# Reordering the first pair and the last two groups of a vision tower with a mixture-of-experts layer, and the end of its last loop

**Profiler page.** How to read it: one execution, slowest core, us unless ns; L and a number is a source line. 1 busy time by engine, 2 the same in 40 slices (tenths; PEclk the granted TensorE clock), 3 DMA queues, 4 the chain that set the end, 5 groups by cost and what they waited for, 6 DMA issues and landing times.

```text
span 265.6 us, 5730 instructions
## 1 busy us (share of the span) xinstructions
PE 232.0 (87%) x2288; PEld 206.5 (78%) x2288; DVE 142.3 (54%) x377; ACT 91.1 (34%) x248; POOL 88.5 (33%) x95
## 2 busy tenths in 40 slices
PE   8988989799999899899899799997999999999500
PEld 8886888679887788779799789876898898984200
DVE  0057844787835788546874975452766232332105
ACT  0838662435533327441333222104333233322100
POOL 5026001265002492021743105027466455422110
PEclk9999999999999999799999999999999999999955
DMA  7703698005101015001000001437998699910135
GB/s 262 317 2 118 246 424 344 2 0 191 48 2 27 0 15 225 2 0 25 2 0 2 0 2 28 120 97 245 353 381 301 180 321 386 380 36 17 33 112 191
DMA packets 13378, 36.13 MB, mean 136 GB/s; under 512 B 1924, under 2 KB 6100, under 8 KB 13092
## 3 DMA queue, kind: packets, MB, share of 16 engines
q1 hardware_dynamic: 10420, 30.82, 32.2%
q0 software_dynamic: 1776, 3.25, 3.9%
q10 hardware_dynamic: 1152, 1.65, 1.7%
HBM read 32.13 MB, written 3.59 MB: 134 GB/s over the span
## 4 chain that ended last, share of the span: by engine, by line
PE 58%; DVE 14%; issue 12%; POOL 6%; DMA 5%; ACT 4%; POOLq 0%; SPq 0%; ACTq 0%; DVEq 0%
PE banks L1518 7%; PE banks L1585 6%; PE banks L1388 6%; PE banks L1726 5%; POOL parts L669 3%; PE banks L1535 3%; PE banks L1758 3%; PE banks L1605 3%; PE banks L1720 3%; PE banks L1410 2%; PE banks L1467 2%; PE banks L1415 2%; PE banks L1423 2%; PE banks L1367 2%; DMA patches<-parts 2%
## 5 line engine op out<-in xcount | busy, mean ns | idle before, releaser
L669 POOL DMA_INDIRECT parts<-front,entry_rows x18 | 19.0, 1058 | 32.1 <-DVE front L1317 31.8
L1518 PE MATMUL banks<-experts,front 96*96 96x208 f32 x160 | 29.5, 339 | 0.0
L1518 PEld LDWEIGHTS banks<-experts,front 96*96 96x96 f32 x160 | 25.7, 163 | 2.2 <-DVE logits L1131 0.3
L612 POOL TENSOR_TENSOR experts<-experts 96x416 f32<-96x416 f32 x20 | 21.2, 1068 | 17.8 <-DVE experts L1077 17.8
L1726 PE MATMUL banks<-probs_by_key,experts 128*128 128x112 f32 x192 | 25.5, 282 | 0.0
L1726 PEld LDWEIGHTS banks<-probs_by_key,experts 128*128 128x128 f32 x192 | 22.6, 191 | 1.7
L1077 DVE TENSOR_TENSOR experts<-banks,constants 96x416 f32<-96x416 f32 x40 | 21.3, 581 | 4.3 <-PE banks L1518 3.7
L566 POOL TENSOR_TENSOR rstd_a<-variance_a,constants 128x2 f32<-128x2 f32 (+1 forms) x8 | 6.9, 862 | 47.3 <-DVE variance_a L954 32.7
L663 POOL DMA_INDIRECT front<-moe_in,entry_rows x19 | 18.1, 953 | 11.9 <-issue 5.3
L1306 DVE TENSOR_TENSOR probs_by_key<-banks,probs_by_key 128x112 f32<-128x112 f32 x48 | 10.6, 269 | 20.4 <-ACT probs_by_key L898 17.7
L898 ACT ACTIVATE probs_by_key<-banks 128x112 f32<-128x112 f32 x48 | 11.4, 264 | 29.0 <-PE banks L1726 29.0
(11 more groups left out here) (213 smaller groups left out, 445.7 us busy)
## 6 DMA issues: line engine op xcount, KB each, us to landing
experts<-wgu SPq DMA_DIRECT2D x16, 576.0 KB, 6.1
experts<-wgu SPq DMA_DIRECT2D x6, 768.0 KB, 6.1
experts<-wdn SPq DMA_DIRECT2D x16, 288.0 KB, 5.1
patches<-xp SPq DMA_DIRECT2D x6, 384.0 KB, 5.6
experts<-wdn SPq DMA_DIRECT2D x1, 2304.0 KB, 13.1
front<-fw SPq DMA_DIRECT2D x1, 1840.0 KB, 6.9
front<-fw SPq DMA_DIRECT2D x1, 776.0 KB, 9.0
attended<-xp SPq DMA_DIRECT2D x2, 384.0 KB, 7.7
```

Source lines behind the costliest of these rows:

```text
L612: pool.tensor_tensor(to, w.tmp[:, n % 2, :, 0], w.tmp[:, n % 2, :, 1], ALU.add).then_inc(rope_add, 1)
L669: pool.indirect_dma_start(parts, bass.IndirectOffsetOnAxis(ent_rows[rows_of(j), 1, j:j + 1], 0), xy[rows_of(j), j * D:j * D + D], None).th ...
L1518: last = mm(w.ps[(2, 3, 0)[n % 3]][0:C, CT * e:CT * e + CT], wqk2[:, k, (n + 4) % 5, e, :], real(w.fTb, k), start=(k == 0), stop=(k == 1))
```

**Timings so far.**

- median of 3 runs: 267.78 us
- profiled execution: time, span: 267.6 us, 265.6 us
- PE busy, weight loads busy: 232.0 us (87%), 206.5 us
- DVE, ACT, POOL busy: 142.3, 91.1, 88.5 us
- mean granted TensorE clock: 0.968

**Reference program.**

```python
h = patches(x) @ W + b + pos;  h = concat([cls_tok, h])          # 832 tokens x 192
h = h + attn1(layernorm(h))       # 12 heads of 16, causal, biases
y = layernorm(h)
a = y + attention(rms_norm(y, norm1_w), w_qkv, w_out)   # rope, 12 query heads, 3 key heads of 64
logits = rms_norm(a, norm2_w) @ w_router                # 16 experts
vals, idx = top_k(softmax(logits), 2);  vals /= vals.sum()
moe = sum_e combine[:, e] * ((silu(x @ gate[e]) * (x @ up[e])) @ down[e])
out = h + a + moe
```

**Change tried.** Five things move. The first patch tile and the embedding weights are loaded in halves that alternate, the rest of the constants waits for the first halves, and 13 matmuls on zeros stand ahead of the first patches instead of 19; the matmul that makes the base of the embedding follows the first patch tile and uses another bank. For the first pair, TensorE and ACT no longer go through `lead`: the turn of group 1 (a2) comes between values and queries of group 0, and group 0 is taken ahead in a5 to a8; DVE and POOL keep `lead`. `keep_busy` ahead of b1(0) drops from 9 to 4. For groups 2 and 3, b1(3) moves into b2(2), the logits of group 2 (b3) into b2(3), softmax and weighing of group 2 on DVE into the rotation of group 3, and b4(2), b5(2) ahead of b3(3); two runs of 4 and 8 `keep_busy` there are dropped. In the shared tiles TensorE and DVE test `used == j` ahead of `used > j`. Only ACT keeps its form there.

```diff
--- before.py
+++ after.py
@@ -62,7 +62,7 @@
     _C[_name] = (_n, _w)
     _n += _w
 NCONST = _n
-NFIRST = _C["mask1"][0]
+NFIRST = _C["head_of_row"][0]
 
 
 _F = {}
...
@@ -467,8 +468,13 @@
                 a, b = _F[name][0], sum(_F[last])
                 sp.dma_start(front[:, a:b], fw[:, a:b]).then_inc(done, 16)
 
-            load_x(0)
-            load_front("bcls", "wpatch", patch_w_in)
+            a, b = _F["bcls"][0], sum(_F["wpatch"])
+            for n in range(2):
+                cols = slice(n * PK * 64, (n + 1) * PK * 64)
+                sp.dma_start(patches(0)[:, cols], xp[0][:, cols]).then_inc(begin_in[n], 16)
+                half = b - PK * D // 2
+                cols = slice(half, b) if n else slice(a, half)
+                sp.dma_start(front[:, cols], fw[:, cols]).then_inc(begin_in[n], 16)
             load_x(1)
             load_x(2)
             load_x(3)
@@ -705,10 +711,10 @@
         def _(act):
 
             act.dma_start(ct[:, 0:NFIRST], cst[:, 0:NFIRST]).then_inc(first_in, 16)
+            act.wait_ge(begin_in[0], 32)
             act.dma_start(ct[:, NFIRST:], cst[:, NFIRST:]).then_inc(consts_in, 16)
 
             act.wait_ge(first_in, 16)
-            act.wait_ge(consts_in, 16)
             for g in range(2):
                 act.activation(A[g].q1_all[C:128].rearrange("p c (i q) -> p (c i) q", q=32),
                                eye[C:128, C:128].unsqueeze(1).to_broadcast([32, 2 * GI, 32]), ACT.Copy)
...
@@ -741,6 +745,7 @@
                     act.activation(w.k1[:, c].rearrange("p i k -> p (i k)"), w.ps[2][0:C, CT * c:CT * c + CT],
                                    ACT.Identity, bias=small[:, 2 + c:3 + c]).then_inc(k_ready, 1)
                 if g == 0:
+                    a2(1)
                     act.wait_ge(pads_a, 4)
                     act.wait_ge(v_done, 1)
                     copy_values(w, (0, 1))
@@ -748,6 +753,8 @@
                 for c in range(2):
                     act.activation(w.q1[:, c, :], w.ps[3][0:C, 256 * c:256 * c + 256], ACT.Identity,
                                    bias=small[:, c:c + 1]).then_inc(q_ready, 1)
+                if g == 0:
+                    copy_values(w, (2, 3))
                 if g:
                     act.wait_ge(v_done, g + 1)
                     copy_values(w, (0, 1))
@@ -779,7 +786,7 @@
                 for c in range(2):
                     act.activation(w.fTb[:, 256 * c:256 * c + 256], w.ps[0][0:C, 256 * c:256 * c + 256], ACT.Identity,
                                    scale=small[:, 6 + c:7 + c]).then_inc(ut_ready, 1)
-                if g in (0, 3):
+                if g == 0:
 
                     mask_rows(w)
 
...
@@ -866,19 +876,20 @@
                 a7(g + 2)
                 b7(g)
             b2(2)
+            keys(2)
             b1(3)
-            keys(2)
+            b2(3)
+            mask_rows(B[3])
             gate_exp(0)
-            b2(3)
-            copy_ranks()
             keys(3)
             b3(2)
+            copy_ranks()
             b4(2)
+            b5(2)
             b3(3)
-            b5(2)
+            b6(2)
             b4(3)
             b5(3)
-            b6(2)
             b6(3)
             b7(2)
             b7(3)
...
@@ -1067,6 +1078,10 @@
                 for n in range(5):
                     if n == 1 and g < 2:
                         a1(g + 2)
+                    if n == 1 and g == 3:
+                        softmax(2, 1, B[2], 104)
+                    if n == 2 and g == 3:
+                        weigh(2)
                     dve.wait_ge(eo_done, g * 5 + (n + 1))
                     if n >= 2:
 
@@ -1111,19 +1126,29 @@
                 dve.wait_ge(pv2_done, g + 1)
                 dve.tensor_copy(w.ot2_by_image[:, 2:4], w.by_image[:, 2:4]).then_inc(ot2_d, 1)
 
-            def b6(g):
-                w = B[g]
-                for t in range(GT):
-                    dve.wait_ge(wo_done, g * GT + (t + 1))
-                    dve.tensor_tensor(w.zB[:, t, :], w.ps[(3, 0)[t]][:, 0:D], w.zB[:, t, :], ALU.add).then_inc(x2_ready, 1)
+            def attended_sum(g, t):
+                w = B[g]
+                dve.wait_ge(wo_done, g * GT + (t + 1))
+                dve.tensor_tensor(w.zB[:, t, :], w.ps[(3, 0)[t]][:, 0:D], w.zB[:, t, :], ALU.add).then_inc(x2_ready, 1)
+
+            def mean_square(g):
                 dve.wait_ge(sq_ready, g * GT + GT)
                 dve.tensor_scalar(ve[1][:, :], ms[:, :], 1.0 / D, RMS_EPS, ALU.mult, ALU.add).then_inc(ve_ready[3], 1)
-                if g < 2:
-                    a6(g + 2)
+
+            def rows_to_route(g):
+                w = B[g]
                 dve.wait_ge(rs_ready[3], g + 1)
                 for t in range(GT):
                     dve.scalar_tensor_tensor(w.u[:, t, :], w.zB[:, t, :], rs[1][:, t:t + 1], w2row,
                                              ALU.mult, ALU.mult).then_inc(u_ready[1], 1)
+
+            def b6(g):
+                for t in range(GT):
+                    attended_sum(g, t)
+                mean_square(g)
+                if g < 2:
+                    a6(g + 2)
+                rows_to_route(g)
 
             def b8(g):
                 w = B[g]
@@ -1201,16 +1226,17 @@
             b2(2)
             choose(0)
             b2(3)
-            softmax(2, 1, B[2], 104)
-            weigh(2)
+            b4(2)
+            b5(2)
+            place(0)
             softmax(3, 1, B[3], 104)
-            b4(2)
+            attended_sum(2, 0)
             weigh(3)
-            b5(2)
+            attended_sum(2, 1)
+            mean_square(2)
             b4(3)
-            place(0)
             b5(3)
-            b6(2)
+            rows_to_route(2)
             b6(3)
             b8(2)
             b8(3)
@@ -1335,13 +1361,13 @@
             used = tiles_used(dve)
 
             def shared_tiles(j):
+                with dve.If(used == j):
+                    scaled_y(j - 1)
                 if j < STEPS:
                     with dve.If(used > j):
                         gated_wide(j)
                         scaled_y(j - 1)
                         shared_tiles(j + 1)
-                with dve.If(used == j):
-                    scaled_y(j - 1)
 
             shared_tiles(E)
 
@@ -1383,8 +1409,11 @@
                 if g >= 2:
 
                     pe.wait_ge(q_ready, g * 2)
-                pe.wait_ge(x_in[n % 4], (n // 4 + 1) * 16)
+                if n:
+                    pe.wait_ge(x_in[n % 4], n // 4 * 16 + (16 if n % 4 else 0))
                 for k in range(PK):
+                    if n == 0 and k % (PK // 2) == 0:
+                        pe.wait_ge(begin_in[k // (PK // 2)], 32)
                     last = mm(bank[:, D * t:D * t + D], patches(n)[:, 128 * k:128 * k + 128], wpatch[:, k, :],
                               start=(k == 0), stop=(k == PK - 1))
                 last.then_inc(patch_done, 1)
@@ -1393,6 +1422,9 @@
                 if g < 2:
                     for t in range(GT):
                         patch(g, t)
+                        if g == 0 and t == 0:
+                            pe.wait_ge(first_in, 16)
+                            mm(ps[6][:, 0:D], const("who", 2), bcls, start=True, stop=True).then_inc(base_done, 1)
 
             def a2(g):
                 w = A[g]
@@ -1486,7 +1518,7 @@
             def b1(g):
                 w = B[g]
                 if g == 0:
-                    keep_busy(w.ps[0], 9)
+                    keep_busy(w.ps[0], 4)
                 elif g < 3:
 
                     pe.wait_ge(x2_ready, g * 2)
@@ -1511,8 +1543,10 @@
                         pe.wait_ge(rope_mul, g * 5 + (n - 2))
                     if g < 2 and n == 4:
                         a2(g + 2)
-                    if g == 3 and n == 4:
-                        ranks(0)
+                    if g == 2 and n == 4:
+                        b1(3)
+                    if g == 3 and n == 1:
+                        b3(2)
                     for e in range(2):
                         for k in range(2):
                             last = mm(w.ps[(2, 3, 0)[n % 3]][0:C, CT * e:CT * e + CT], wqk2[:, k, (n + 4) % 5, e, :],
@@ -1526,9 +1560,6 @@
                 pe.wait_ge(kbd2_ready, g + 1)
                 pe.wait_ge(mask_b, 1 if g < 3 else 2)
                 pe.wait_ge(v2_ready, g + 1)
-                if g == 2:
-
-                    pe.wait_ge(ranks_read, 1)
                 for t in range(GT):
                     for i in range(IPT):
                         for e in range(2):
@@ -1544,7 +1575,7 @@
                     for t in range(GT):
                         patch(3, t)
                 else:
-                    keep_busy(w.ps[3], (0, 8, 4, 0)[g])
+                    keep_busy(w.ps[3], (0, 8, 0, 0)[g])
                 pe.wait_ge(p2_ready, g + 1)
                 for n in range(G):
                     for t in range(GT):
@@ -1601,17 +1632,14 @@
                 last.then_inc(lg_done, 1)
 
             pe.wait_ge(fill_set, 1)
```

(61 more changed lines are left out.)

**Estimate beforehand.** TensorE was taken as the bound wherever the change acts, with slack in dummies, waits and one branch: 4.0 + 2.0 + 2.3 = 8.3 us of 267.8, 0.8 given back, so 260.3 us, range 257.0 to 264.3.

**Outcome.** The kernel now needs 1.0% less time.

The changed kernel takes 265.12 us, median of 4 runs (264.62 to 265.62), against 267.86 us (4 runs, 267.71 to 268.35): ratio 0.9895, 95% interval 0.9872 to 0.9917. It is faster, by 2.7 us and not by 7.5. The profiled execution took 265.15 us with a span of 263.0 us, 2.6 us less than before.

What follows compares the result with a forecast made beforehand.

Steps and rivals of the forecast that it cites:

- Last two groups: Groups 2 and 3: softmax of group 2 fills TensorE's 4.4 us without use; DVE becomes the limit, so 2.0 us gained.
- 0.8 us given back: Whole kernel: 0.8 us taken off the 8.3 us sum for waits that appear in between.
- Start: Up to group 0's second attention: earlier patches and the new order of the first pair bring 4.0 us.
- first patches 2.3 us earlier: Kernel start: thirteen dummies end near 5.9 us, patches start at 6.5 to 7 us, 2.3 us earlier.
- the new order of the first pair: Groups 0 and 1: removes group 1's 1.33 us wait for ACT, four dummies cover the layer norm; 1.7 us more.
- The shift is carried along: After the start of group 0's second attention: what follows is tied by the same order and keeps the 4.0 us.
- End: Shared tiles: falling through removes the 2.71 us of issue and pays two short jumps earlier; 2.3 us net.
- The strongest way to the other side: Every taken branch costs 2.71 us, end loses 2.7; start and last groups bring under 2: 268.8 us; slower given 0.04.

**Why the prediction was wrong.**

The prediction was 260.3 us, with a range of 257.0 to 264.3; 265.12 us was measured, against 267.86 before. It had the direction and the end right, and the start too large by 1.5 us. The step that failed is the one for the last two groups: it never priced the removal of dummy matmuls, matmuls whose result nobody reads.

**Last two groups: forecast 2.0 us faster, measured 2.65 us slower. This is the main cause.** The kernel before ran twelve dummy matmuls there, 3.0 us, which I counted with a wait of 1.35 us as 4.4 us without use, of which the new order would fill 2.0. That VectorE (DVE) would become the limit was right: TensorE stood 1.50 us, waiting for DVE. What the sum left out followed: 1.4 us after that wait the granted clock went from 1.00 (2.4 GHz) to 0.50 (1.2 GHz) for some 7 us, then once more for some 3.4 us; the attention logits of group 3 took 5.46 us, its projection 5.80. The stretch from the values of group 2 to the turn of group 3 took 44.19 us, against 41.54 before. With eight dummies put back in the 1.50 us gap and nothing else changed, the clock stayed at 1.00, the logits took 3.16 us, the projection 4.14, and the stretch 39.51 us. So the lower clock cost 44.19 - 39.51 = 4.7 us. With dummies in this and the later gaps the kernel took 260.1 us, ratio 0.9675 to the kernel before on the same chip (268.35 us). With the order and the dummies of the last groups put back alone it took 262.1 us, ratio 0.9753 against 0.9895 for the whole change, so the part as written cost more than it brought. The Trainium skill bears on such a stretch ("TensorE: Matmul & The Clock Gate", "Part 1: The HAM clock gate"): the array's clock is gated to half or full rate by how busy the engine has been of late. By that page, the traces agree: a stretch in which the clock did not change reads either 0.50 or 1.00.

Two agreements in these numbers are partly luck. With the eight dummies in, the new order gained 41.54 - 39.51 = 2.03 us, which is the forecast of 2.0, but not out of the 4.4 us that it was taken from. A wait of 1.01 us for ScalarE (ACT) ahead of the values of group 3, which the forecast did not count, is gone; the dummies and waits behind the logits only fell from 4.7 us (3.0 of dummies, waits of 0.36 and 1.35) to 4.0 (1.94 of dummies, waits of 0.48, 0.57 and 0.99). And the 4.7 us of clock are nearly the whole distance of 4.8 us between forecast and result only because the other errors cancel: 1.5 us too much for the start, against 0.4 us too little for the end and 0.8 us given back without need.

The lesson was in the page before: the row of granted clock had one digit 7 in the middle, in slice 17. There TensorE had stood 1.00 us waiting for DVE and 0.56 us for ACT, the clock fell to 0.50 at about 109 us, and the projection behind it took 5.00 us where that of group 3, at 1.00, took 4.06:

```profile
110.44 5.00 PE L1585 MATMUL banks<-front,attended 128*128 128x192 f32 x24
```

I read the dummies as slack.

**Start: forecast 4.0 us, measured 2.4 to 2.5 us.** The right mechanism, mis-sized. The forecast had two terms, first patches 2.3 us earlier and 1.7 us more from the new order of the first pair. The first patches began 2.47 us earlier (6.69 against 9.16 us), but for other reasons in part. Thirteen dummies in place of nineteen were reckoned in proportion, to end near 5.9 us; they ended at 6.90, since they took 5.86 us where nineteen had taken 7.07, so that the six that were dropped were worth 1.2 us. The rest came from the base matmul, 0.5 us, and its 0.5 us hand-over to DVE, which had been ahead of the first patch. The matmul still has to run, now between two tiles, and the first tile took 2.6 us where the next took 2.2, with a wait for its second half (2.2 to 2.6 us in the five traces that have this start). So the turn of group 0 that follows four tiles began only 1.35 us earlier (15.71 against 17.06 us). The new order of the pair brought about 1.0 us more up to the second attention of group 0 (45.21 against 47.58 us), less than the 1.7 I gave it: the wait of 1.33 us for ACT is gone, but the logits of group 1 now wait 1.49 us for DVE, which waits for the keys that ACT copies behind 2 x 2.0 us of values. Moving half of those copies behind the keys and queries of group 1 removed that wait and put 1.28 and 0.87 us of other waits for ACT in its place; the second attention began 0.4 us later still, and the time did not move (ratio to the kernel before 0.9901 against 0.9895). That wait could go without a gain, because ACT had no less to do.

**The shift is carried along: right.** 2.4 us at the start of group 0's second attention were 2.5 us where group 2's begins, so the 0.8 us that I gave back for new waits in between were not lost there.

**End: forecast 2.3 us, measured 2.7 us.** Right. In the shared tiles the last turn of the hidden rows starts 1.11 us after the start of the down projection ahead of it, at 247.53 us, where it had started 3.89 us after it, at 250.24; the pause of 2.71 us between the two is gone. The two short jumps that TensorE now takes over the new block cost nothing that shows: the first shared step starts at 239.91 us against 239.84 and the last down projection but one at 246.42 against 246.35. The strongest way to the other side had two halves. That each taken branch costs 2.71 us whatever its length is out. That start and last groups together bring under 2 us came true (2.5 - 2.65 by the traces), but mainly by the clock that fell behind the wait for DVE: with the clock up and the later waits for DVE as they were, the last groups gained. The Trainium skill has the likely reason for the pause ("Runtime: NRT & Kernel Launch", "Instruction fetch mechanics"): a taken branch whose target is not in the part of the program already held waits for a fetch. By that page, the traces agree, as the jump over all nested tiles cost 2.71 us and those over one step's turn and down projection none. The DMA view shows one such transfer too. From 247.0 to 250.5 us the kernel before has one packet on the instruction queue q8; it starts between 247.4 and 247.5 us, as the pause begins, and by its share of 16 engines it takes 1.2 us. After the change there is none between 246.0 and 249.7 us.

```profile
q8 instruction: 1, 0.02, 2.2%
```

Which engine the queue serves, and what fills the other 1.5 us of the pause, is not shown.

**Sum.** By the traces: 2.5 (start) - 2.65 (last groups) + 2.7 (end) = 2.6 us, the difference of the spans, 265.6 - 263.0.

Open: why the clock fell a second time after the 0.99 us gap in the changed kernel, and did not after the same gap when the eight dummies stood ahead of an earlier one. It was not isolated. Nor were the four dummies that were dropped behind the logits of group 2: the eight alone were enough in the one trace there is, but two of the four runs with them had a lower mean clock.

**What to carry to other kernels.**

Ahead of a change that removes dummy matmuls or lets TensorE wait in a new place, price the clock too: here a gap of 1.5 us was followed by 7 us at half the clock and with the fall behind it cost 4.7 us, three times the gap. When matmuls of the same shape grow longer in the new trace, look at the granted clock by stretch ahead of looking for waits. And in a branch chain known only at run time, put the code of the last step where it is reached by falling through, so that the long jump comes after the work and not ahead of it; here, in one program, that was worth 2.7 us.

**What the runs showed of the hardware.**

- The price of a short stop came late: the granted clock read 1.00 throughout the 1.50 us stop and for 1.4 us of work behind it, then 0.50 for 7 us in which TensorE was fully busy.
- A fall of the clock was not tied to the length of its gap alone: 0.99 us of waiting was followed by a fall in the changed kernel and by none where eight dummies had ended 11 us ahead of that wait. From 104 to 112 us the granted clock was 0.81 before and 0.79 after, behind 1.00 and 0.56 us of waiting in both; in the run with the moved copies, with waits of 1.01 and 0.56 us at nearly the same place, it was 1.00.
- Runs of one kernel differed by 3.9 us with their mean granted clock: with the eight dummies 259.41 us at 0.981 and 263.3 us at 0.966.
- The first dummies of the program were slow though the granted clock reads 1.00 there (from 1 to 8 us, kernel before): thirteen took 5.86 us, 0.45 us each, and sixteen records of the same shape, eight matmuls, took 1.94 us at 148.80 us, 0.24 us each. The reason is open.
- A taken branch on TensorE cost 2.71 us over the whole nest of tiles and nothing that shows over one step's turn and down projection (up to 3 transposes and 12 matmuls). One instruction fetch of 1.2 us began as the 2.71 us did.
